# First attention of a two-layer block: keys and queries split and stacked along the contraction, scores computed a second time turned, maxima added in PSUM, softmax sums from a column of ones

### Which function is being tuned?

```python
x = x + xattn(layernorm(x), ctx, ctx)          # the stage that the change rewrites
qh = split_heads(q @ Wq.T + bq)                # 16 heads x 8 channels
kh = split_heads(k @ Wk.T + bk)
vh = split_heads(v @ Wv.T + bv)
scores = einsum('bhqd,bhkd->bhqk', qh, kh) * (1 / sqrt(8))
attn = softmax(scores, axis=-1)
out = einsum('bhqk,bhkd->bhqd', attn, vh).transpose(0, 2, 1, 3).reshape(B, L, D)
out = out @ Wo.T + bo
# then x + experts(layernorm(x)), x + a second attention (heads of 64), x + experts(top 2)
```

### What was edited?

A unit becomes one head and four batches. Projected keys and queries are cut into a float32r high and low part; three parts of eight rows each (high, low, high of the keys; high, high, low of the queries) and eight zero rows are stacked over 32 partitions per head, by stores to memory and loads back, once for a group. Scores are four float32r matmuls of 128 columns in a unit, on 32 rows. They are computed only for the maxima. The maxima of four units are transposed, laid out block-diagonally (`shift`) and added in PSUM to a second set of scores with keys on the partitions, by a matmul of 512 columns with `pick`. One exponential of 512 columns follows. The values carry a column of ones, so that the weighing gives the sums; per four units ScalarE copies the result, a float32 matmul spreads the sums, VectorE inverts 128x512 numbers and GpSimd multiplies. The store of the blank slots moves from SyncE's queue after the loads to ScalarE's at the start. The maxima run six units ahead. Places of a few norm steps are shifted by a unit.

```diff
-                    ins = pe.matmul(ps[:, :], A.q[g % 2][:, tile(b)], A.k[block % 2][:, keys], start=True, stop=True)
...
+                self.keys = [wkq_lo, b_("keys", [128, QUADS * GROUP], F32R)]
+                self.queries = [wkq_hi, b_("queries", [128, QUADS * GROUP], F32R)]
+                self.negmax = b_("negmax_b", [128, 3 * 4 * BPG])
...
+            def score(n):
+                g = n // UNITS
+                pe.wait_ge(A.stacked[g % 2], 32 * (g // 2 + 1))
+                until(pe, A.maxed, n - 1)
+                for b in range(BPG):
+                    ins = pe.matmul(bank[n % 2][:, tile(b)], head(A.queries, n, b), head(A.keys, n, b), start=True, stop=True)
+                ins.then_inc(A.scored, 1)
...
+            def turn_max(block):
+                pe.wait_ge(A.maxed, 4 * (block + 1))
+                until(pe, bank6.read, bank6.before(("shift", block)))
+                at = A.negmax_at(4 * block)
+                pe.transpose(bank[6][0:4 * BPG, 0:128], A.negmax[:, at:at + 4 * BPG], ident[:, :]).then_inc(bank6.filled, 1)
+            def score_turned(n):
+                block, j = divmod(n, 4)
+                ps = bank[2 + n % 2]
+                pe.wait_ge(bank6.read, bank6.done(("shift", block)))
+                until(pe, A.exped, n - 1)
+                pe.matmul(ps[:, :], A.pick[:, tile(j)], A.shift[block % 2][:, :], start=True, stop=False)
+                for b in range(BPG):
+                    ins = pe.matmul(ps[:, tile(b)], head(A.keys, n, b), head(A.queries, n, b), start=False, stop=(b == BPG - 1))
+                ins.then_inc(A.turned, 1)
+            def weigh(block, half):
+                g, quad = divmod(block, QUADS)
+                pe.wait_ge(A.exped, 4 * (block + 1))
+                if half == 0:
+                    until(pe, A.inverted, block - 1)
+                    pe.wait_ge(bank7.read, bank7.done(("V", 0, BPG * g + BPG - 1)))
+                for b in (2 * half, 2 * half + 1):
+                    for j in range(4):
+                        at = (b * H + 4 * quad + j) * 32
+                        ins = pe.matmul(bank[4 + block % 2][32 * j:32 * j + 32, tile(b)], A.v[g % 2][:, at:at + 32],
+                                        A.pt[(4 * block + j) % 7][:, tile(b)], start=True, stop=True)
+                ins.then_inc(A.weighed, 1)
+            def spread_sums(block):
+                pe.wait_ge(A.raw_copied, block + 1)
+                pe.matmul(bank[4 + block % 2][:, :], A.spread[:, :], A.raw[block % 2][:, :],
+                          start=True, stop=True).then_inc(A.sums, 1)
...
+            for n in range(A.ahead):
+                score(n)
+            turn_max(0)
+            for n in range(NU + 6):
+                if n + A.ahead < NU:
+                    score(n + A.ahead)
+                if n < NU:
+                    score_turned(n)
+                if n % BPG == 2 and n // BPG + 1 < NU // BPG:
+                    turn_max(n // BPG + 1)
+                if n % 4 in (1, 2) and 4 < n < NU + 4:
+                    weigh(n // 4 - 1, n % 4 - 1)
+                if n % 4 == 1 and n >= 9:
+                    spread_sums(n // 4 - 2)
+                for job in A.projections(n):
+                    project(*job)
...
+            def high(g, job):
+                act.wait_ge(bank6.filled, bank6.upto(("qk", 0, g, job)))
+                until(act, A.stored[job], 48 * g)
+                act.activation(A.high[job][:, :], bank[6][:, :], ACT.Identity,
+                               bias=(A.bias["k"], A.bq_scaled)[job][:, :]).then_inc(A.kq_high, 1)
+            def exps(n):
+                act.wait_ge(A.turned, n + 1)
+                until(act, A.weighed, 2 * ((n - 7) // 4 + 1))
+                act.activation(A.pt[n % 7][:, :], bank[2 + n % 2][:, :], ACT.Exp).then_inc(A.exped, 1)
+            def raw_copy(block):
+                act.wait_ge(A.weighed, 2 * (block + 1))
+                until(act, A.divided, block - 1)
+                act.activation(A.raw[block % 2][:, :], bank[4 + block % 2][:, :], ACT.Copy).then_inc(A.raw_copied, 1)
...
+            def divide(block):
+                g, c = divmod(block, QUADS)
+                p.wait_ge(A.inverted, block + 1)
+                if g and c == 1:
+                    p.wait_ge(bank7.filled, bank7.done(("O", 0, BPG * g - 1)))
+                p.tensor_tensor(A.ot[:, group(A.ot_slot(g, c))], A.raw[block % 2][:, :], A.inverse[block % 2][:, :],
+                                ALU.mult).then_inc(A.divided, 1)
...
+            def low(g, job):
+                v.wait_ge(A.kq_high, 2 * g + job + 1)
+                until(v, A.stored[job], 48 * g)
+                v.scalar_tensor_tensor(out=A.low[job][:, :], in0=bank[6][:, :], scalar=(A.bias["k"], A.bq_scaled)[job][:, 0:1],
+                                       in1=A.high[job][:, :].bitcast(F32), op0=ALU.add, op1=ALU.subtract
+                                       ).then_inc(bank6.read, 1)
+            def row_max(n):
+                block, j = divmod(n, 4)
+                v.wait_ge(A.scored, n + 1)
+                if j == 0 and block >= 3:
+                    v.wait_ge(bank6.filled, bank6.upto(("shift", block - 3)))
+                at = A.negmax_at(n)
+                v.tensor_reduce(A.negmax[:, at:at + BPG], bank[n % 2][:, :].rearrange("p (b s) -> p b s", b=BPG),
+                                AX_X, ALU.max, negate=True).then_inc(A.maxed, 1)
+            def shift(block):
+                v.wait_ge(bank6.filled, bank6.upto(("shift", block)))
+                until(v, A.turned, 4 * (block - 1))
+                r = 4 * BPG
+                v.tensor_tensor(A.shift[block % 2][0:r, :].rearrange("p (b q) -> p b q", b=BPG),
+                                bank[6][0:r, 0:128].rearrange("p (o q) -> p o q", o=1).to_broadcast([r, BPG, 128]),
+                                A.own_batch[:, :].rearrange("p (b o) -> p b o", o=1).to_broadcast([r, BPG, 128]),
+                                ALU.mult).then_inc(bank6.read, 1)
+            def invert(block):
+                v.wait_ge(A.sums, block + 1)
+                until(v, A.divided, block - 1)
+                v.reciprocal(A.inverse[block % 2][:, :], bank[4 + block % 2][:, :]).then_inc(A.inverted, 1)
...
+            for n in range(A.ahead):
+                row_max(n)
+            shift(0)
+            for n in range(NU + 7):
+                if 0 < n <= NU:
+                    for job in A.side_at[n - 1]:
+                        side(*job)
+                if n + A.ahead < NU:
+                    row_max(n + A.ahead)
+                if n % BPG == 3 and n // BPG + 1 < NU // BPG:
+                    shift(n // BPG + 1)
+                for job in A.projections(n):
+                    low(*job)
+                if n in CONTEXT_STEPS:
+                    split_context(v, CONTEXT_STEPS.index(n))
+                if n % 4 == 2 and n >= 10:
+                    invert(n // 4 - 2)
...
+        def first_sync(sp, A, g):
+            for job, scratch in enumerate((stack_k, stack_q)):
+                sp.wait_ge(bank6.read, bank6.done(("qk", 0, g, job)))
+                if g:
+                    sp.wait_ge(A.stacked[(g - 1) % 2], 32 * ((g - 1) // 2 + 1))
+                parts = (A.high[job], A.low[job], A.high[job]) if job == 0 else (A.high[job], A.high[job], A.low[job])
+                for i, part in enumerate(parts):
+                    sp.dma_start(scratch.rearrange("(a r) t -> a r t", r=32)[:, HD0 * i:HD0 * (i + 1), :],
+                                 part[:, :].bitcast(F32)).then_inc(A.stored[job], 16)
+            if g == 0:
+                sp.wait_ge(A.zero_rows, 32)
+            until(sp, A.turned, UNITS * (g - 1))
+            for job, (scratch, buf) in enumerate(((stack_k, A.keys), (stack_q, A.queries))):
+                sp.wait_ge(A.stored[job], 48 * (g + 1))
+                sp.dma_start(buf[g % 2][:, :].rearrange("p (k t) -> p k t", k=QUADS).bitcast(F32),
+                             scratch.rearrange("(k p) t -> p k t", k=QUADS)).then_inc(A.stacked[g % 2], 16)
...
             load_weights(sp, X0, 0)
+            first_sync(sp, A0, 0)
+            first_sync(sp, A0, 1)
             load_weights(sp, X0, 1)
...
+            act.wait_ge(blanked, 1)
+            act.dma_start(slots.rearrange("b (r c) -> (b r) c", c=ROW).rearrange("(p n) c -> p n c", p=128),
+                          blank[:, :].rearrange("p (o c) -> p o c", o=1).to_broadcast([128, (BLOCKS + 128) * RPP // 128, ROW])
+                          ).then_inc(cleared_slots, 16)
...
-            p.memset(A0.v[:, :], 0.0).then_inc(A0.cleared, 1)
+            for part in A0.v:
+                p.memset(part[:, :], 0.0)
+            for part in [A0.pick] + A0.shift:
+                ins = p.memset(part[:, :].bitcast(F32), 0.0)
+            ins.then_inc(pool_own, 1)
             p.wait_ge(pool_own, 1)
+            p.wait_ge(A0.kq_loaded, 64)
```

(163 more changed lines are left out.)

377 lines of the change are left out of this document (159 added, 218 removed).

### What does the profiler show before the change?

The page is one execution under the profiler, slowest core; times in us unless marked ns, Lnnn a source line. Parts: engine busy times, 40 slices in busy tenths (PEclk is TensorE's granted clock), DMA queues, the critical chain, the costliest instruction groups (busy, mean ns, idle before and its releaser), DMA issues.

```text
span 827.4 us, 15594 instructions
## 1 busy us (share of the span) xinstructions
PE 708.6 (86%) x4446; PEld 531.6 (64%) x4446; DVE 586.0 (71%) x1430; ACT 536.2 (65%) x1707; POOL 382.3 (46%) x356
## 2 busy tenths in 40 slices
PE   4697988888899999999998999989999986769970
PEld 2244545444767777778686767767778766659970
DVE  4769596876578878877887775786785654737654
ACT  1685655757467888898786876665676723437760
POOL 4687566653023333331401584678636340435451
PEclk9999999999999999999999999999999997979995
DMA  5000999000312222201200043233100026479934
GB/s 166 1 1 2 154 165 128 1 2 1 103 53 105 77 77 76 75 23 54 105 0 2 1 138 109 82 112 125 61 2 27 2 73 250 150 265 336 361 116 152
DMA packets 42267, 77.20 MB, mean 93 GB/s; under 512 B 5548, under 2 KB 32432, under 8 KB 37328
## 3 DMA queue, kind: packets, MB, share of 16 engines
q1 hardware_dynamic: 39696, 72.06, 29.6%
q0 software_dynamic: 2496, 4.24, 1.5%
HBM read 53.37 MB, written 23.82 MB: 93 GB/s over the span
## 4 chain that ended last, share of the span: by engine, by line
PE 58%; DVE 20%; issue 9%; DMA 5%; ACT 3%; POOL 3%; DVEq 0%; SPq 0%; POOLq 0%; ACTq 0%
PE bank L678 9%; PE bank L680 8%; PE bank L679 8%; PE bank L770 5%; PE bank L749 5%; PE bank L784 4%; PE bank L1282 3%; DVE xn L322 3%; PE bank L1283 3%; PE bank L1284 3%; PE bank L810 3%; DMA y<-slots 3%; DVE hl__x L1345 2%; DVE negmax L984 2%; ACT p L882 1%
## 5 line engine op out<-in xcount | busy, mean ns | idle before, releaser
L882 ACT ACTIVATE p<-bank,negmax 128x128 f32<-128x128 f32 x512 | 181.1, 374 | 73.3 <-DVE negmax L984 73.0
L952 POOL TENSOR_TENSOR p<-p,rtotal 128x512 f32<-128x512 f32 x128 | 134.9, 1058 | 96.1 <-DVE rtotal L991 96.0
L984 DVE TENSOR_REDUCE negmax<-bank 128x4 f32<-128x512 f32 x128 | 87.7, 686 | 81.4 <-PE bank L680 43.6
L1345 DVE TENSOR_TENSOR hl__x<-h__x,hh__x 128x512 fp32r<-128x512 f32 x144 | 116.6, 825 | 37.8 <-ACT hh__x L1334 36.1
L1332 ACT ACTIVATE h__x<-bank,b 128x512 f32<-128x512 f32 x144 | 99.1, 688 | 44.9 <-PE bank L680 24.5
L882 ACT ACTIVATION_READ_ACCUMULATOR p<-bank,negmax 128x1 f32 x512 | 109.5, 214 | 0.0
L784 PEld LDWEIGHTS bank<-ident,p 128*128 128x128 f32 x512 | 64.4, 145 | 53.6 <-issue 28.0
L1334 ACT ACTIVATE hh__x<-bank,b 128x512 fp32r<-128x512 f32 x144 | 98.0, 681 | 0.0
L784 PE MATMUL bank<-ident,p 128*128 128x128 f32 x512 | 80.5, 281 | 6.8 <-POOL p L952 5.9
L700 ACT ACTIVATE k_hi<-bank 128x512 fp32r<-128x512 f32 x64 | 38.2, 599 | 66.0 <-PE bank L680 64.5
L770 PE MATMUL bank<-k,q 128*128 128x512 f32 x128 | 73.6, 660 | 7.8 <-issue 3.7
(11 more groups left out here) (197 smaller groups left out, 1782.7 us busy)
## 6 DMA issues: line engine op xcount, KB each, us to landing
halves<-w_split SPq DMA_DIRECT2D x13, 1088.0 KB, 7.5
w_both<-w_split SPq DMA_DIRECT2D x10, 1088.0 KB, 8.3
w_split<-w_both SPq DMA_DIRECT2D x8, 1088.0 KB, 5.0
slots<-blank SPq DMA_DIRECT2D x1, 8450.0 KB, 55.2
gate__x<-gate_rows SPq DMA_DIRECT2D x7, 1024.0 KB, 4.8
w_raw<-in_w SPq DMA_DIRECT2D x9, 512.0 KB, 3.9
y<-slots SPq DMA_DIRECT2D x23, 130.0 KB, 3.5
w_raw<-in_w SPq DMA_DIRECT2D x4, 544.0 KB, 5.9
```

Source lines behind the costliest of these rows:

```text
L882: ins = act.activation(A.p[n % SLOTS][:, j * 128:(j + 1) * 128], bank[n % 2][:, j * 128:(j + 1) * 128], ACT.Exp, bias=negmax[:, col:col + ...
L952: p.tensor_tensor(pr, pr, rtotal[:, s:s + 4].rearrange("p (h o) -> p h o", o=1).to_broadcast([128, 4, 128]), ALU.mult).then_inc(A.normed, 1)
L984: v.tensor_reduce(negmax[:, s:s + 4], bank[n % 2][:, :].rearrange("p (h s) -> p h s", h=4), AX_X, ALU.max, negate=True).then_inc(A.maxed, 1)
L1345: v.tensor_tensor(X.h_lo[r][:, :], X.h[r][:, :], X.h_hi[r][:, :].bitcast(F32), ALU.subtract).then_inc(X.lo_done, 1)
```

### How fast was the old version?

| | |
|---|---|
| median of 3 runs | 827.23 us (825.7 to 831.07) |
| the profiled execution's own time | 829.22 us |
| its span | 827.4 us |
| PE, PEld busy | 708.6 us (86%), 531.6 us (64%) |
| DVE busy | 586.0 us (71%) |
| ACT busy | 536.2 us (65%) |
| POOL busy | 382.3 us (46%) |
| chain that ended last | PE 58%, DVE 20%, issue 9%, DMA 5%, ACT 3%, POOL 3% |
| first attention | first scores at 19.14 us, last copy of its output (L1007) at 205.60 us |
| storing the blank slots | 8450 KB, 55.2 us from issue to landing |

### Did it help?

Run time went up by 17.6%.

The changed kernel takes 975.4 us (median of 4 runs, 968.54 to 979.84) against 828.1 us: a ratio of 1.176, 95% interval 1.171 to 1.181. It is 147 us slower.

The account below looks back on a forecast made before the run. TensorE was taken as nearest to its limit in the first attention. Going from 2.9 to 2.3 us a unit, 64 times 0.6, saves about 40 us; against it 6 us at the start and 3 at the end give 796 us, range 768 to 838.

Parts of the forecast that it names:

- What bounds the stage: First attention: TensorE is nearest to its limit, 17.55 of 20 us busy between 40 and 60 us.
- What ScalarE and GpSimd lose: First attention, per unit: ScalarE swaps about 2.3 us for some 0.7; GpSimd loses nearly all its 1.08 us and the masking.
- The price of the new matmuls: TensorE, per unit: eight score matmuls 0.5 to 0.9 us, plus 0.22 for one of 512 columns, plus 0.25 for a float32 quarter.
- What TensorE did before: First attention: about 2.6 us of TensorE a unit, of which float32 scores (1.12 us) and transposes (0.6 us) go.
- The slow path named: First attention: 128-column float32r matmuls stream as slowly as float32; eight cost 1.8 us, TensorE about 3.2 us a unit, about 840 us.
- The start: Kernel start: 6 us added by stacking through memory beside the 8450 KB store and more fills on GpSimd.
- The reciprocal: VectorE, first attention: a slow reciprocal of 128x512 would take some of the gain; no size given.

### Why was the prediction wrong?

The forecast was 796 us, 768 to 838; the kernel took 975.4 us, against 828.1 before. The main cause is that TensorE, which bounds the first attention, ran it at 1.2 GHz for most of the time once the scores came from short matmuls, 128 columns on 32 of its 128 rows: 0.58 of full speed in the last 160 us of scores, against 0.96 before. A unit of scores (one head, four batches, two sets of four such matmuls and one of 512 columns that adds the maxima, called the pick) takes 2.81 us at the low level and 1.61 us at the high one where its two sets stand apart, as in 46 of the 64 units. In the other 18 one set runs beside a set of the next head on other rows, and a unit takes 1.79 and, as an estimate, 1.02 us. By the 0.58, five sixths of those 160 us were at the low level. TensorE was busy 262 us in the attention, against 157 before, and if the same share holds for all of it, some 95 of the 104 us by which the attention grew are the price of the low level (an estimate from these unit times).

- **What bounds the stage: right.** The forecast said that TensorE does. After the change ScalarE waited 236 us for its second scores and VectorE 85 us for its first.
- **What ScalarE and GpSimd lose: right, and worth nothing.** In the attention ScalarE's busy time fell from 120 to 57 us and GpSimd's from 118 to 41 us, off the path: one exponential of 0.60 us replaced four with their sums of 2.3 us.
- **The price of the new matmuls: the step that failed.** The forecast priced eight score matmuls at 0.5 to 0.9 us, the pick at 0.22 and the spreading of the sums at 0.25, all from durations at the high clock, and supposed without a word that the clock would hold. With all 128 rows used in the score matmuls the clock was 0.77 and the kernel took 934.5 us. That is half of the way back to 0.96, so the 32 rows are shown as a part of the cause and not as the whole. With float32 scores on 32 rows, twice the passes, it was 0.55 and 1073.0 us, although TensorE worked 60.00 of 60 us in one stretch. Removing waits did not raise it: with a product in place of the reciprocals it was 0.60 and 953.3 us, with a start 27 us sooner 0.58 and 952.2 us.
- **The same step, at the high clock.** A unit's eight score matmuls and the pick take 1.61 us there with the sets apart and about 1.02 us side by side, 1.44 in the mean, where the forecast had 0.72 to 1.12. With all rows used they take 1.18 us. The 32-row form thus costs 0.43 us beside 128-row matmuls and wins 0.16 where two sets run together.
- **What TensorE did before: mis-sized.** The forecast started from 2.6 us of TensorE work a unit and took off 1.72 for scores and transposes, from the durations of records, whose ends overlap the next matmul's start. From start to start these two took 0.96 and 0.53 us, 1.49 in all, and units without side work came every 1.85 us:

```profile
45.01 1.12 PE L770 MATMUL bank<-k,q 128*128 128x512 f32 x2
45.97 0.60 PE L784 MATMUL bank<-ident,p 128*128 128x128 f32 x4
46.50 0.43 PE L804 MATMUL bank<-pt,v 128*32 128x128 f32 x8
46.86 1.12 PE L770 MATMUL bank<-k,q 128*128 128x512 f32 x2
```

The new unit, 1.44 us with 0.29 us of weighing and 0.25 us of spread sums, needs about 1.98 us even at the high clock. There was no TensorE time to be gained.

- **The slow path named: wrong mechanism, right place.** The strongest way to the other side was short float32r matmuls at four times the price of a column, 1.8 us for eight, 3.2 us of TensorE a unit and 840 us. By its own terms, 0.3 us more than the 2.9 of a unit before, 64 times, and 9 us at the ends, that is about 855 us, outside the range. At the high clock the eight on 32 rows take 0.59 + 0.59 us, not 1.8; at the low one they take 2 x 1.04 us.
- **The start: right in kind, over six times too small.** It was 39 us, not 6. With the 8450 KB store of blank slots moved behind the stacking, the first scores came at 31.0 us instead of 58.3 and the kernel took 952.2 us, so the store beside it is 27 us of the 39. The other 12 stayed; they hold the detour through memory and its preparation, which no run takes apart. Three transfers in a row on the chain took 12 to 15 us each beside the store; the two of them that do the stacking took 4.3 and 7.1 us without it. The Trainium skill, "DMA: Bandwidth & Descriptors", Queues, rings and completion order, says that each DMA engine takes packets of its queues by turns, and the longer landings agree.
- **The reciprocal: named, not priced.** 128x512 take 3.35 us on VectorE, where a product of that size takes 0.68. The forecast put VectorE at 1.9 us a unit; its busy time in the attention was 142.9 us, or 2.2 a unit, as before (142.5), and 53.4 of them are the 16 reciprocals. With products in their place alone the kernel was 22 us faster. The Trainium skill, "VectorE: DVE Perf Modes", in its walk through the 8-slice pipeline, says that the reciprocal is an iterative division; a time 4.9 times as long agrees.

With all rows, no reciprocals and the store late the kernel took 867.1 us, still 39 us over the one before: 12 us of start, 23 us of attention at a clock of 0.83, 4 us behind it. Why the clock is not full even then stays open. Score matmuls on all rows help, but short streams between weight loads, which all these kernels share, were not separated from them: doing the pick matmul, which uses all rows, twice raised the clock only to 0.64 (987.6 us).

### What carries over to other kernels?

Before trading long matmuls on all rows for many short ones on a quarter of them, ask whether the high TensorE clock will survive: work out the stage at half clock too, as a full queue of work did not keep it up here. Read the work of an engine from start to start, not from the sum of its records. If matmuls on 32 rows are to pay, put sets on different rows next to each other, with nothing on 128 rows between. A large store with no reader for hundreds of microseconds belongs behind the transfers that the first work waits for, and above all behind a new detour through memory.

### What was not expected?

- TensorE stayed at 1.2 GHz while busy without a gap, from 80 to 115 us in the changed kernel and 60.00 of 60 us with float32 scores. The Trainium skill, "TensorE: Matmul & The Clock Gate", Part 1, calls the throttled state the default and says that activity releases it. The default is seen here: the first scores run at the low level in every run. The release did not follow in these stretches.
- The clock column reads 1.00 until the first change on record (115 us in the changed kernel). A matmul of known length tells the level there: the pick took 0.80 us.
- 32-row and 128-row matmuls in turn cost about 0.43 us a unit at the high clock (1.61 against 1.18 us), while eight 32-row matmuls on two groups of rows took as long as four (1.06 against 1.04 us at the low clock).
- The three edits together gave 108 us and alone 86 us in sum: the reciprocals were partly hidden behind the slow TensorE. TensorE's waits for VectorE's `shift` were 19.3 us in the changed kernel and 43.2 us with all rows used alone, and 8.1 us with all three edits.
